# Mixing products of v, r and g from two row groups at once, tanh z written twice, and a copy placed amid the tanh

## What was changed

The products of v, r and g are made from two row groups: j = 0 from the path's old place, j = 1 from a second place, where both its `Wx2` rows and its tanh z are stored again. The products of j = 0 and j = 1 alternate. ACT so writes eight tanh tiles where it wrote five. It writes w, k and v, then copies the quantised rows, then writes v again, r twice and g twice. The read-out of bank z is signalled by the last of them, as before; TensorE waits for both banks of a path before its first product. The products of w and k are made as before.

```diff
+PATH_AGAIN = {"v": 1, "r": 2, "g": 3}
...
-            def mus(n, *paths):
-                if "w" in paths:
-                    pe.wait_ge(s["ztanh"], n + 1)
-                elif "v" in paths:
-                    pe.wait_ge(*read_out("front", n, "z"))
+            def mixing(job, path, row, slot, j, a):
+                return mm(job.bank[:, C * a:C * a + C], wx2[row:row + RLO, slot, (2 * j + a) * P:(2 * j + a) * P + P],
+                          zx[row:row + RLO, PATH_N[path], :], start=True, stop=True, tile_position=(row, 0))
+
+            def mus_pair(n, *paths):
+                pe.wait_ge(s["ztanh"], 2 * n + 1)
                 for j in range(2):
                     jobs = [use("front", n, "mu", path, j) for path in paths]
                     for job in jobs:
                         if job.again:
                             pe.wait_ge(job.freed, job.before)
...
+            def mus_split(n, path):
+                if path == "v":
+                    pe.wait_ge(s["ztanh"], 2 * n + 2)
+                elif path == "r":
+                    pe.wait_ge(*read_out("front", n, "z"))
+                places = [(RLO * (PATH_N[path] % 4), PATH_N[path] // 4), (RLO * PATH_AGAIN[path], 1)]
+                jobs = [use("front", n, "mu", path, j) for j in range(2)]
+                for job in jobs:
+                    if job.again:
+                        pe.wait_ge(job.freed, job.before)
+                for a in range(2):
+                    for j, job in enumerate(jobs):
+                        last = mixing(job, path, *places[j], j, a)
+                        if a == 1:
+                            last.then_inc(job.full, 1)
...
-            def f_tanh(n):
+            def f_tanh(n, path, again=False):
                 job = use("front", n, "z")
...
+                z = job.bank[r:r + RLO, C * (k // 4):C * (k // 4) + C]
+                if again:
+                    r = RLO * PATH_AGAIN[path]
+                ins = f(zx[r:r + RLO, k, :], z, ACT.Tanh)
+                if path == "k" or path == "v" and again:
+                    ins.then_inc(s["ztanh"], 1)
+                elif path == "g" and again:
+                    ins.then_inc(job.freed, 1)
...
                 if ahead:
-                    f_tanh(p)
+                    f_tanh(p, "w")
+                    f_tanh(p, "k")
+                    f_tanh(p, "v")
                 if back:
                     k_quantized(k)
+                if ahead:
+                    f_tanh(p, "v", True)
+                    for path in "rg":
+                        f_tanh(p, path)
+                        f_tanh(p, path, True)
...
+    for path, r in PATH_AGAIN.items():
+        pack[RLO * r:RLO * r + RLO, lo + D:lo + 2 * D] = A["Wx2"][PATH_N[path]]
```

More of the change, by code:

```diff
@@ L619, in mus @@
                         for path, job in zip(paths, jobs):
[L620 to L624, removed]
+                            last = mixing(job, path, RLO * PATH_N[path], 0, j, a)
                             if a == 1:
                                 last.then_inc(job.full, 1)
+            def mus_split(n, path):
[13 more added lines that the diff above has]
+                            last.then_inc(job.full, 1)
             def project(n, path, name, weight, j, tiles, width=P):
@@ L953, in turn @@
                 if ahead:
-                    mus(p, "w", "k")
+                    mus_pair(p, "w", "k")
                 if back:
@@ L957, in turn @@
                 if ahead:
-                    mus(p, "v")
+                    mus_split(p, "v")
                 if fold_now:
@@ L972, in turn @@
                     f_decay(p)
-                    mus(p, "r")
+                    mus_split(p, "r")
                 if fold_now:
@@ L990, in turn @@
                 if ahead:
-                    mus(p, "g")
+                    mus_split(p, "g")
                 if back:
@@ L1089, in f_turned @@
                     f(xT[:, 2 * j:2 * j + 2, 1:C + 1], ps[:].rearrange("p (a t) -> p a t", a=2), ACT.Copy).then_inc(free, 1)
-            def f_tanh(n):
+            def f_tanh(n, path, again=False):
                 job = use("front", n, "z")
[L1093 to L1101, removed]
+                if path == "w":
+                    act.wait_ge(job.full, job.before + 1)
+                k = PATH_N[path]
+                r = RLO * (k % 4)
+                z = job.bank[r:r + RLO, C * (k // 4):C * (k // 4) + C]
[6 more added lines that the diff above has]
+                    ins.then_inc(job.freed, 1)
             def f_tanh_w(n):
```

## What the kernel has to compute

```python
delta = jnp.pad(x[:, :-1], ((0, 0), (1, 0), (0, 0))) - x
z = jnp.tanh((x + delta * mu_x) @ Wx1).reshape(Bn, Ln, 5, RLO)      # RLO = 32
mus = jnp.einsum('blnr,nrd->blnd', z, Wx2)                           # Wx2: 5 x 32 x 512
mr, mw, mk, mv, mg = (mus[:, :, i] for i in range(5))
r = (x + delta * mr) @ Wr
w = jnp.tanh((x + delta * mw) @ Ww1) @ Ww2 + bw
k = (x + delta * mk) @ Wk
v = (x + delta * mv) @ Wv
g = (x + delta * mg) @ Wg
```

## Where the time went without the edit

| | before |
|---|---|
| median of 3 runs | 1162.28 us (1160.05 to 1162.68) |
| profiled execution, its own time | 1160.59 us |
| its span in the profile | 1158.8 us |
| TensorE matmuls busy | 1046.3 us, 90% |
| VectorE busy | 885.1 us, 76% |
| ScalarE (ACT) busy | 573.0 us, 49% |
| mixing products (L622, TensorE) | 320 instructions, 66.6 us |
| chain that ended last | PE 55%, DVE 22%, issue 9%, ACT 6%, DMA 5% |
| mean granted TensorE clock | 0.963 of full speed |

### Profiler output for the unedited kernel

How to read it: one execution, slowest core, us unless ns; L and a number is a source line. 1 busy time by engine, 2 the same in 40 slices (tenths; PEclk the granted TensorE clock), 3 DMA queues, 4 the chain that set the end, 5 groups by cost and what they waited for, 6 DMA issues and landing times.

```text
span 1158.8 us, 15401 instructions
## 1 busy us (share of the span) xinstructions
PE 1046.3 (90%) x5048; PEld 628.8 (54%) x5078; DVE 885.1 (76%) x1503; ACT 573.0 (49%) x1262; POOL 316.4 (27%) x212
## 2 busy tenths in 40 slices
PE   6968988499999999899999999999999999889785
PEld 4546546344674467545763467447744676345444
DVE  3338957997798788787898779877897878756674
ACT  3352457345554456354645464455544564466444
POOL 0015322442215312352045213522154124401000
PEclk9879998799999999999999999999999999989898
DMA  9975977442016300532035202620162006212000
GB/s 338 412 256 156 283 267 294 99 119 74 20 35 166 109 19 20 130 92 91 12 81 145 91 1 55 182 73 19 26 175 104 6 19 149 100 43 73 1 19 19
DMA packets 64147, 126.64 MB, mean 109 GB/s; under 512 B 6336, under 2 KB 39360, under 8 KB 60096
## 3 DMA queue, kind: packets, MB, share of 16 engines
q1 hardware_dynamic: 62048, 110.92, 31.3%
q10 hardware_dynamic: 2016, 14.68, 3.7%
HBM read 71.05 MB, written 20.97 MB: 79 GB/s over the span
## 4 chain that ended last, share of the span: by engine, by line
PE 55%; DVE 22%; issue 9%; ACT 6%; DMA 5%; POOL 2%; SPq 1%; DVEq 0%; ACTq 0%; POOLq 0%
PE bank L499 32%; PE bank L761 4%; DVE work L1616 4%; PE bank L807 3%; PE bank L622 3%; DVE work L1744 3%; DMA work<-in_ffn 2%; PE bank L682 2%; PE bank L513 2%; DVE work L1743 2%; POOL work L2028 1%; DVE st L1753 1%; DVE work L1727 1%; PE bank L798 1%; DVE work L1544 1%
## 5 line engine op out<-in xcount | busy, mean ns | idle before, releaser
L499 PE MATMUL bank<-work,wp 128*128 128x256 f32 (+2 forms) x960 | 225.9, 390 | 4.6 <-DVE work L1544 2.6
L499 PEld LDWEIGHTS bank<-work,wp 128*128 128x128 f32 (+2 forms) x960 | 174.2, 185 | 48.8 <-issue 16.4
L499 PE MATMUL bank<-wf,work 128*128 128x512 bf16 x738 | 169.6, 382 | 14.3 <-issue 7.1
L2005 POOL TENSOR_TENSOR work<-work 128x512 f32<-128x512 f32 x64 | 70.5, 1122 | 388.0 <-DVE work L1571 388.0
L2014 POOL TENSOR_TENSOR work<-work 128x1024 f32<-128x1024 f32 x60 | 144.5, 2412 | 109.4 <-DMA work<-work 109.4
L1616 DVE TENSOR_TENSOR_SCAN work<-bank,work 128x256 f32<-128x256 f32 x240 | 160.6, 733 | 8.1 <-POOL work L2014 1.8
L499 PEld LDWEIGHTS bank<-wf,work 128*128 128x128 bf16 x768 | 72.6, 98 | 106.1 <-issue 9.6
L761 PE MATMUL bank<-gv,work 128*128 128x512 f32 x256 | 119.2, 604 | 2.6 <-ACT work L1189 2.1
L499 PE MATMUL bank<-gv,work 128*128 128x512 f32 x256 | 117.3, 602 | 0.2
L1177 ACT ACTIVATE work<-bank,st 128x64 f32<-128x64 f32 x256 | 76.2, 323 | 70.2 <-DVE st L1677 69.9
L1744 DVE TENSOR_TENSOR work<-work 128x1024 f32<-128x1024 f32 (+1 forms) x80 | 82.1, 1026 | 0.0
(11 more groups left out here) (162 smaller groups left out, 1548.9 us busy)
## 6 DMA issues: line engine op xcount, KB each, us to landing
work<-work SPq DMA_DIRECT2D x240, 128.0 KB, 2.5
gv<-g_scratch SPq DMA_DIRECT2D x16, 1024.0 KB, 5.7
gv<-v_scratch ACTq DMA_DIRECT2D x14, 1024.0 KB, 5.0
wf<-in_pairs SPq DMA_DIRECT2D x7, 1792.0 KB, 8.6
v_scratch<-wf SPq DMA_DIRECT2D x64, 128.0 KB, 6.6
g_scratch<-gv SPq DMA_DIRECT2D x8, 1024.0 KB, 8.6
xin<-in_x SPq DMA_DIRECT2D x8, 512.0 KB, 3.5
work<-in_ffn SPq DMA_DIRECT2D x1, 4096.0 KB, 27.0
```

The source lines that it names most:

```text
L499: last = mm(dst, l, r, start=(n == 0), stop=(n == len(pairs_) - 1), **kw)
L2005: g.tensor_tensor(a, a, xT[:, 2 * j:2 * j + 2, 1:C + 1], ALU.add).then_inc(s["mixed"], 1)
```

## A guess before measuring

TensorE was taken as the limit; six middle turns at +0.8 us gave +4.8, the first two gave back about 1, so +3.8 on 1162.28 made 1166 us, range 1160 to 1169.5.

## On the chip

New time over old: 1.0139, so slower.

| | before | after |
|---|---|---|
| median of 4 runs | 1161.87 us | 1177.25 us (1175.53 to 1180.84) |
| ratio of times after to before | | 1.0139 (95% interval 1.0110 to 1.0167) |
| profiled execution, its own time | 1160.59 us | 1180.84 us |
| its span | 1158.8 us | 1179.0 us |
| mixing products, TensorE busy | 66.6 us | 49.4 us |

The kernel became 1.4% slower, though the mixing products take 17 us less of TensorE. The profiled execution is the slowest of the four, so its 20.2 us of growth are somewhat more than the 15.4 us between the medians.

A forecast was written before the change was run, and what follows sets the result against it.

The forecast's parts named there:

- TensorE is the limit where the change acts: In a middle turn, the chain of waits was said to stay on TensorE from 403 to 433 us.
- Two row groups overlap, 0.95 us less for each path: Products of v, r and g: each shrinks to about 1.0 us, saving 0.95 us three times a turn, 2.85 in all.
- r is worth about 0.05 us and g nothing: Middle turns: VectorE's last butterfly, ending 434.2 us, holds the Hadamard products, leaving r 0.05 us; g precedes a VectorE-set stretch.
- The bank of z is released late and TensorE stands 1.8 us: Before the second half of w and k: bank z free about 413.45 us, TensorE ready at 411.6, losing about 1.8.
- The first two turns give back about 1 us: The two first turns have no copy amid the tanh, so they may give back about 1 us.
- +1.8 (stall) - 0.95 (v) - 0.05 (r): Sum for each of six middle turns, stall less savings of v and r: +0.8 us, together +4.8 us.

## Review

### Why the change made the kernel slower, and where the prediction was right and wrong

The main cause is one PSUM bank that is released too late, and what TensorE's clock did in answer. The bank holds z, the input of the tanh on ACT. The second half of the products of w and k writes the same bank, and the last tanh that reads z releases it. The change put the copy of the quantised rows and five tanh before that release. TensorE therefore stood idle for 2.0 to 2.1 us in each of the six middle turns, and in five of them the granted clock fell to 1.2 GHz for a time afterwards. Of the 20.1 us that the six turns grew by in the profiled execution, the wait less the gain of v is about 8.6 us and the clock about 11.5 us. That execution was the slowest of four; between the medians the growth is 15.4 us. With repeated products in place of the idle time, the clock stayed at 1.00 and the kernel took 1164.3 us instead of 1177.3. With the copy moved behind the tanh, idle time 0.45 us, it took 1158.5 us. With the bank released after five tanh, it took 1155.4 us, against 1160.6 before.

The forecast was 1166 us, from 1160 to 1169.5; the time was 1177.25 us. Point by point:

- "TensorE is the limit where the change acts": right. What TensorE lost there reached the end nearly whole, 20.1 of 20.2 us.
- "Two row groups overlap, 0.95 us less for each path": right in kind. Eight instructions of v take 1.13 us in place of 1.99; from start to start the gain was 0.86 us, not 0.95. The Trainium skill, "TensorE: Matmul & The Clock Gate", section "Why this matters for your kernels", says that matmuls with few contraction rows run at the same time when they lie in different row groups; the trace agrees, 1.13 against 1.99 us.
- "r is worth about 0.05 us and g nothing": right in kind. From the decay product to the first Hadamard product, the stretch with r in it, the kernel after is 0.1 to 0.2 us shorter than before, and 0.57 us of idle time waiting for VectorE appeared ahead of the Hadamard products (0.48 in the last two turns). The forecast named the last butterfly as what holds them; the first Hadamard products had started before that one ended (433.24 against 434.2 us), so it is an earlier one. TensorE's wait of 1.88 us at the end of the turn, behind g, became 1.93 us.
- "The bank of z is released late and TensorE stands 1.8 us": right in mechanism, sized too low. The five tanh behind the copy took 1.93 us, not 1.75, and the idle time was 2.0 to 2.1 us. Breaking the sixteen products of w and k in two cost another 0.27 us, so the wait was worth 2.28 us. With the 0.86 us of v taken off, a turn without a clock fall cost +1.41 us where the sum had +0.8. Six times that difference is 3.7 us.
- "The first two turns give back about 1 us": nothing of it shows. At the decay product of the second turn both traces stand within 0.04 us of each other.
- The step that failed was a term that the sum "+1.8 (stall) - 0.95 (v) - 0.05 (r)" did not have: the clock behind the stall. It was worth 0, 1.7 or about 3.2 us in a turn, 11.5 us together, where all the counted terms of the six turns came to +4.8 us. The prediction treated the idle time as time lost once. But TensorE, which had run at 2.4 GHz in this stretch before (granted clock 1.00), in two of the turns made the second half of w and k in 2.07 instead of 1.13 us and sixteen gate products in 5.87 instead of 3.63 us, and in three more turns it ran part of this stretch at 1.2 GHz. With this term the sum comes to 4.8 + 3.7 + 11.5 = 20.0 us, which is the growth of the six turns.

The Trainium skill, "TensorE: Matmul & The Clock Gate", section "Part 1: The HAM clock gate", states that the clock has the levels 1.2 and 2.4 GHz, set by how busy TensorE has lately been. The trace agrees: behind the 2 us stands the granted clock is 0.50 to 0.66 in five turns, and with the stand filled it is 1.00.

What stays open is why one turn of the changed kernel escaped the fall, and two turns with the products of v, r and g in one row group again, though their wait was as long. The kernel before shows the same uncertainty: TensorE waits 1.5 to 1.9 us for VectorE at the end of five of its turns, and behind one of these waits, in the fourth turn, the clock fell for part of the time (0.65 over the next 4.9 us; sixteen products took 5.36 instead of 3.67 us). So the length of the wait alone does not decide it, and a reader could have learnt from the trace before that a stand of about 2 us can cost clock. No run splits v alone and leaves r and g as they were; that the latter are worth nothing rests on the traces.

### What to carry to other kernels

When an instruction is moved or doubled on a helper engine, look at which buffer's release stands behind it and who waits for that, and not only at when its result is needed: here the data of w and k were ready in time, and the bank was not. Release a shared bank as early as possible, by making second copies from SBUF after the release. And price a new stand of TensorE, even one of 2 us, as the wait plus what the slower clock may cost behind it. Here that was 11.5 us on top of 12.2 us of idle time in six turns. As it differs from turn to turn, give it a range.

### What the runs showed of the hardware

- An idle time of 2.0 to 2.1 us on a TensorE that had run at 2.4 GHz was followed by a lower clock in 5 of 6 turns, and in 4 of 6 of the kernel with the products unsplit; idle times of 0.27 to 0.54 us at the same place were followed by none in twelve turns of two kernels. A fall cost 1.7 or about 3.2 us.
- Waits of 1.5 to 1.9 us at the end of a turn, with VectorE as the releaser, were followed by a lower clock in 1 of 5 turns of the kernel before and in 1 of 5 of the changed one, both times in the fourth turn (granted clock 0.65 and 0.69 behind the wait).
- Products repeated into banks that TensorE holds anyway kept the clock up: TensorE did 128 more matmul instructions, and the kernel took 1164.3 us instead of 1177.3, about 1% less.
- The second half of w and k, eight instructions from two row groups, takes 1.13 us at 2.4 GHz and 2.07 us at 1.2 GHz.
- On ACT a tanh of 32 x 256 from PSUM takes 0.37 us, and a copy of the same size from SBUF to SBUF 0.41 us; the second places can be written either way at nearly the same price.
